# Decoder layer: GpSimd operations cut to 256 columns, TensorE's side jobs moved, experts and combination rewritten as one stage

### What is the reference?

```python
x = layernorm(x + gated_linear_attention(x))        # 16 heads
# cross attention: 16 heads of 16
qh, kh, vh = heads(x @ Wq.T), heads(ctx @ Wk.T), heads(ctx @ Wv.T)
attn = softmax(einsum('bnhc,bmhc->bhnm', qh, kh) * SCALE)
x = layernorm(x + (einsum('bhnm,bmhc->bnhc', attn, vh) @ Wo.T + bo))
# experts: each of 32 experts takes its top 8 tokens of every batch
probs = softmax(x @ gate_w.T + gate_b, axis=tokens)
vals, idx = top_k(probs, 8)                          # per batch and expert
merged = sum_k vals[k] * x[idx[k]]                   # (8, 32, 256)
h = gelu([merged, 1] @ w1)                           # w1: 32 x 257 x 1024
o = [h, 1] @ w2                                      # w2: 32 x 1025 x 256
out[idx[k]] += vals[k] * o                           # scatter back
x = layernorm(x + out)
```

### Which lines change?

The splitting into parts, the copies of x and the addition of bo are issued on GpSimd in pieces of 256 columns. Eight side jobs of the cross attention move to other steps, and within a step the value product now stands ahead of the projections and of the transposes of x. Experts and combination become one stage: its loops are unrolled, each group's output is spread to rows by products with a 0/1 table into PSUM instead of going through memory, the last w2 load is split in two, and the combination works on units of 256 tokens with four products on 32-row tiles; in 6 of the 16 units TensorE adds x in PSUM by an identity product.

```diff
-TAIL_STEPS = 18
+TAIL_STEPS = 30
-OUTPUTS, X1T, PROJECT_V1, PROJECT_Q, MERGE, PROJECT_O, NORM = 1, 0, 1, 2, 3, 5, 7
-PROJECT_K, X2T, COPY_X2, GATE, GATE_EXP, TOP8, TOP8_T, PICK, PICK_T = (7, 11), 9, 10, 11, 13, 14, 15, 16, 17
-PROJECT_V0 = 17
+OUTPUTS, X1T, PROJECT_V1, PROJECT_Q, MERGE, PROJECT_O, NORM = 1, 0, 1, 2, 4, 5, 7
+PROJECT_K, X2T, COPY_X2, GATE, GATE_EXP, TOP8, TOP8_T, PICK, PICK_T = (7, 12), 9, 10, 13, 15, 16, 17, 28, 29
+PROJECT_V0 = 20
@@ cross_attention, parts: split of K or Q
-        def parts(eng, ops, n, count):
+        def parts(eng, ops, n, count, pieces=1):
...
-            ops.tensor_tensor(high, r, zeros, ALU.add)
+            for c in range(pieces):
+                ops.tensor_tensor(cut(high, c), cut(r, c), zeros, ALU.add)
             eng.drain()
...
@@ TensorE, one step
+                    if now and s:
+                        pe.wait_ge(act_evac, CA_ACT.count(sec, b, ("s", s - 1, 1)) + 2)
+                        values(b, s - 1)
+                    elif prev and s == 0:
+                        pe.wait_ge(act_evac, CA_ACT.start[sec] + 2 + ((b - 1) * CA_ACT.per_batch if sec == "mid" else 0))
+                        values(b - 1, STEPS - 1)
                     if now and s == PROJECT_V1:
                         project_v(1)
...
                         if s == PROJECT_V0:
                             project_v(0)
-                    if now and s:
-                        pe.wait_ge(act_evac, CA_ACT.count(sec, b, ("s", s - 1, 1)) + 2)
-                        values(b, s - 1)
-                    elif prev and s == 0:
...
@@ GpSimd
             def add_bo(b):
-                nc.gpsimd.tensor_tensor(xb(b), xb(b), bo[:].unsqueeze(1).broadcast_to([P, G, D]), ALU.add
-                                        ).then_inc(bo_added, 1)
+                for g in range(G):
+                    last = nc.gpsimd.tensor_tensor(xb(b)[:, g], xb(b)[:, g], bo[:], ALU.add)
+                last.then_inc(bo_added, 1)
...
-                    parts(pool, nc.gpsimd, 2, b * 3 + 4)
+                    parts(pool, nc.gpsimd, 2, b * 3 + 4, pieces=4)
...
@@ experts_and_combine: loads
+            for j in range(BT):
+                rows = slice(E * j, E * (j + 1))
+                sp.dma_start(b2[rows], dram["w2"][:, F, :]).then_inc(c_loaded, 16)
+                for h in range(2):
+                    t0 = (BT * h + j) * T
+                    sp.dma_start(p8[rows, h, :], sh.p8_dram[:, t0:t0 + T]).then_inc(p_loaded, 16)
...
+            for c0 in range(2):
+                cs = slice(c0 * FC // 2, (c0 + 1) * FC // 2)
+                for j in range(EG):
+                    src = dram["w2"][n * EG + j, 0:F, :].rearrange("(p c) n -> p c n", c=FC)
+                    sp.dma_start(w2[n % 2][:, j, cs, :], src[:, cs, :]).then_inc(w2_part[c0], 16)
...
@@ TensorE
+            def pick_rows(n):
+                pe.wait_ge(o_evac, n + 1)
+                for h in range(2):
+                    for j in range(BT):
+                        last = nc.tensor.matmul(psS[E * j:E * (j + 1), h * D:(h + 1) * D],
+                                                pick[:, BT * h + j, E - EG - EG * n:2 * E - EG - EG * n], og[n % 2][:],
+                                                start=(n == 0 and h == 0), stop=(n == GROUPS - 1 and h == 1),
+                                                skip_group_check=True)
+                last.then_inc(picked, 1)
+            def add_x(u):
+                b, half, bank = unit(u)
+                for g in range(2):
+                    nc.tensor.matmul(bank[:, g * D:(g + 1) * D], sh.ident[:], sh.x[:, G * b + 2 * half + g, :],
+                                     start=(g == 0), stop=False, skip_group_check=True)
+            def combine(s):
+                for g in range(2):
+                    for j in range(BT):
+                        u = BT * s + j
+                        b, half, bank = unit(u)
+                        t0, rows = (2 * half + g) * P, slice(E * j, E * (j + 1))
+                        last = nc.tensor.matmul(bank[:, g * D:(g + 1) * D], p8[rows, b // BT, t0:t0 + P], oall[rows, b // BT, :],
+                                                start=(u not in X_BY_PE), stop=True, skip_group_check=True)
+                last.then_inc(full, 1)
...
@@ ScalarE
-                    nc.scalar.copy(og[n][:], psO[n][:, 0:D])
-                    act.drain().then_inc(o_evac, 1)
-                    for j in range(EG):
-                        act.dma_start(sh.o_dram[bass.ds(it * (2 * EG) + (EG * n + j), 1), :], og[n][BLK * j:BLK * j + B, :]
-                                      ).then_inc(o_saved, 16)
-
-                    act.wait_ge(o_saved, it * 128 + (n * 64 + 64 + 32))
+                nc.scalar.copy(og[n % 2][:], psO[n % 2]).then_inc(o_evac, 1)
...
@@ VectorE
+            for h in range(2):
+                nc.vector.tensor_tensor(oall[:, h, :], psS[:, h * D:(h + 1) * D], b2[:], ALU.add).then_inc(oall_ready, 1)
+            for u in range(UNITS):
...
+                if u not in X_BY_PE:
+                    nc.vector.tensor_tensor(y[:, u], src, sh.x[:, G * b + 2 * half:G * b + 2 * half + 2, :], ALU.add
                                             ).then_inc(summed, 1)
...
```

More of the change, by code:

```diff
@@ L1116, in cross_attention, with cut @@
         block = ctx.enter_context(nc.Block())
-        def parts(eng, ops, n, count):
+        def parts(eng, ops, n, count, pieces=1):
             eng.wait_ge(whole_ready, count)
+            def cut(t, c):
+                w = KV // pieces
+                if n < 2:
+                    return t[:, c * w:(c + 1) * w]
+                return t if pieces == 1 else t[:, c * w // T, c * w % T:c * w % T + w]
             if n < 2:
@@ L1126, in parts @@
                 r = R[:].rearrange("p (h t) -> p h t", h=2)
-            zeros = zero[:].broadcast_to([P, KV]) if n < 2 else zero[:].unsqueeze(2).broadcast_to([P, 2, T])
-            ops.tensor_tensor(high, r, zeros, ALU.add)
+            zeros = zero[:].broadcast_to([P, KV // pieces])
+            if n == 2 and pieces == 1:
+                zeros = zero[:].unsqueeze(2).broadcast_to([P, 2, T])
+            for c in range(pieces):
+                ops.tensor_tensor(cut(high, c), cut(r, c), zeros, ALU.add)
             eng.drain()
-            ops.tensor_tensor(r, r, high, ALU.subtract)
+            for c in range(pieces):
+                ops.tensor_tensor(cut(r, c), cut(r, c), cut(high, c), ALU.subtract)
             eng.drain()
-            ops.tensor_tensor(mid, r, zeros, ALU.add)
+            for c in range(pieces):
+                ops.tensor_tensor(cut(mid, c), cut(r, c), zeros, ALU.add)
             eng.drain()
-            ops.tensor_tensor(low, r, mid, ALU.subtract)
+            for c in range(pieces):
+                ops.tensor_tensor(cut(low, c), cut(r, c), cut(mid, c), ALU.subtract)
             eng.drain().then_inc(parts_ready, 1)
@@ L1404, in body @@
                             project_v(0)
-                    if now and s:
-                        pe.wait_ge(act_evac, CA_ACT.count(sec, b, ("s", s - 1, 1)) + 2)
-                        values(b, s - 1)
-                    elif prev and s == 0:
-                        pe.wait_ge(act_evac, CA_ACT.start[sec] + 2 + ((b - 1) * CA_ACT.per_batch if sec == "mid" else 0))
-                        values(b - 1, STEPS - 1)
                     if maxima:
@@ L1528, in body @@
                 if nxt:
-                    nc.gpsimd.tensor_tensor(xs[:], xb(b + 1), zero[:].unsqueeze(2).broadcast_to([P, G, D]), ALU.add
-                                            ).then_inc(xs_ready, 1)
+                    for g in range(G):
+                        last = nc.gpsimd.tensor_tensor(xs[:, g], xb(b + 1)[:, g], zero[:].broadcast_to([P, D]), ALU.add)
+                    last.then_inc(xs_ready, 1)
                     pool.drain()
@@ L1542, in body @@
                 if nxt:
-                    parts(pool, nc.gpsimd, 0, b * 3 + 5)
-                    parts(pool, nc.gpsimd, 1, b * 3 + 6)
+                    parts(pool, nc.gpsimd, 0, b * 3 + 5, pieces=4)
+                    parts(pool, nc.gpsimd, 1, b * 3 + 6, pieces=4)
             sections(pool, body)
@@ L1665, in _, with pick_table, experts_and_combine @@
             sections(dve, body)
-def experts(nc, sh, dram):
+UNITS = 2 * B
+BT = 4
+def pick_table():
+    q, c = np.arange(P)[:, None, None], np.arange(2 * E - EG)[None, None, :]
+    b = np.arange(B)[None, :, None]
+    return ((q % BLK == b) & (c == E - EG + q // BLK)).astype(np.float32).reshape(P, -1)
+def experts_and_combine(nc, sh, dram, out):
     with ExitStack() as ctx:
@@ L1681, in experts @@
         w2 = [t[:].rearrange("p (e c d) -> p e c d", e=EG, c=FC) for t in sh.w2]
+        y = sh.w1[0][:].rearrange("p (u g d) -> p u g d", u=UNITS, g=2)
         b1r, b1T = sb("b1r", [E, F]), sb("b1T", [P, FC, E])
@@ L1685, in experts, with unit, added_before @@
         og = [sb(f"og_{n}", [P, D]) for n in range(2)]
[L1686 to L1690, removed]
```

(182 more changed lines are left out.)

89 lines of the change are left out of this document (removed).

### What did one profiled run look like?

The page is one execution under the profiler, slowest core; times in us unless marked ns, Lnnn a source line. Parts: engine busy times, 40 slices in busy tenths (PEclk is TensorE's granted clock), DMA queues, the critical chain, the costliest instruction groups (busy, mean ns, idle before and its releaser), DMA issues. The chain is left out here.

```text
span 1976.7 us, 48744 instructions
## 1 busy us (share of the span) xinstructions
PE 1748.2 (88%) x19756; PEld 835.5 (42%) x19756; DVE 1258.2 (64%) x2425; ACT 861.0 (44%) x1036; POOL 545.4 (28%) x658
## 2 busy tenths in 40 slices
PE   6999999999985688989999999999999899976665
PEld 3666666666653133333423433433333333322324
DVE  6667767766743867778678668668677778810005
ACT  3334333433321155645456456446456455651213
POOL 3545564555435132140140140320320300000002
PEclk8999999999996599999999999999999999987675
DMA  6000000000001211202101111112012013246982
GB/s 234 3 3 4 3 3 3 3 3 3 3 3 46 78 41 49 70 8 68 47 26 49 47 50 37 35 50 66 6 50 70 1 61 124 87 171 249 422 360 99
DMA packets 60085, 135.21 MB, mean 68 GB/s; under 512 B 11120, under 2 KB 34192, under 8 KB 51696
## 3 DMA queue, kind: packets, MB, share of 16 engines
q1 hardware_dynamic: 55152, 127.90, 17.7%
q10 hardware_dynamic: 4736, 4.46, 0.7%
HBM read 89.20 MB, written 4.98 MB: 48 GB/s over the span
## 5 line engine op out<-in xcount | busy, mean ns | idle before, releaser
L1567 DVE TENSOR_REDUCE mx<-cpsV 128x1 f32<-128x512 f32 x1024 | 651.3, 684 | 232.8 <-PE cpsV L1270 217.4
L1471 ACT ACTIVATE w<-cpsA 128x1024 f32<-128x1024 f32 x512 | 496.3, 1021 | 378.7 <-PE cpsA L1338 378.6
L1270 PE MATMUL cpsV<-w 96*128 96x512 bf16 x1024 | 339.5, 403 | 65.8 <-DVE mx L1567 51.6
L1292 PE MATMUL cacc<-w 128*32 128x512 f32 x2048 | 282.4, 617 | 0.4 <-ACT w L1471 0.4
L1338 PE MATMUL cpsA<-w 99*128 99x512 bf16 x1024 | 278.2, 394 | 0.3
L1270 PEld LDWEIGHTS cpsV<-w 96*128 96x128 bf16 x1024 | 84.8, 99 | 380.7 <-DVE mx L1567 220.4
L1128 POOL TENSOR_TENSOR w<-w,zero 128x1024 bf16<-128x1024 f32 x21 | 39.7, 1892 | 647.0 <-ACTq L1444 647.0
L606 ACT COPY QK<-psA 128x1024 f32<-128x1024 f32 x64 | 64.8, 1013 | 228.4 <-PE psA L363 228.4
L1338 PEld LDWEIGHTS cpsA<-w 99*128 99x128 bf16 x1024 | 99.6, 100 | 130.2 <-issue 15.1
L714 POOL TENSOR_TENSOR VP<-V,VPF 128x128 f32<-128x128 f32 (+2 forms) x256 | 128.8, 534 | 41.4 <-PE psA L376 36.1
L363 PE MATMUL psA<-XT,wq 128*128 128x512 f32 x256 | 130.6, 634 | 4.7 <-issue 2.9
(11 more groups left out here) (214 smaller groups left out, 2361.8 us busy)
## 6 DMA issues: line engine op xcount, KB each, us to landing
w<-in_w SPq DMA_DIRECT2D x64, 1024.0 KB, 17.6
w<-w SPq DMA_DIRECT2D x192, 128.0 KB, 2.3
w<-w SPq DMA_DIRECT2D x192, 64.0 KB, 2.0
w<-in_ctxT SPq DMA_DIRECT2D x8, 1024.0 KB, 4.9
XT<-in_xT SPq DMA_DIRECT2D x8, 512.0 KB, 6.5
x_tok<-in_x SPq DMA_DIRECT2D x8, 512.0 KB, 10.2
out_y<-y ACTq DMA_DIRECT2D x8, 512.0 KB, 2.9
wq<-in_WqT SPq DMA_DIRECT2D x1, 1024.0 KB, 10.8
```

The source lines that it names most:

```text
L1270: nc.tensor.matmul(out, Qst[q // 2][0:ROWS, hh, g * P:(g + 1) * P], Kst[q // 2][0:ROWS, hh, half * BANK:(half + 1) * BANK], start=True, st ...
L1292: last = nc.tensor.matmul(acc[BLK * jj:BLK * (jj + 1), :], Vc[:, c, 4 * q + jj, :], Pr[:, (2 * s + jj // 2) % 4, (jj % 2) * T:(jj % 2 + 1) ...
L1471: nc.scalar.activation(Pr[:, (2 * s + pp) % 4, :], src, ACT.Exp, scale=CA_SCALE).then_inc(act_evac, 1)
L1567: nc.vector.tensor_reduce(mx[:, q % 2, row, k % 2:k % 2 + 1], full(m[k]), AX_X, ALU.max).then_inc(dve_evac, 1)
```

### How long did it take before?

| | before |
|---|---|
| median of 3 runs | 1978.41 us |
| profiled execution, its own time | 1978.7 us |
| its span in the profile | 1976.7 us |
| TensorE matmul busy | 1748.2 us (88%) |
| VectorE busy | 1258.2 us (64%) |
| ScalarE busy | 861.0 us (44%) |
| GpSimd busy | 545.4 us (28%) |
| mean granted TensorE clock | 0.924 |
| 758 to 908 us (cross attention): TensorE, VectorE, ScalarE, GpSimd busy | 139.97, 110.83, 83.24, 29.90 us |
| 1800 to 1900 us (experts): share of the DMA engines | 1.01 |

### Did it help?

New time over old: 0.9576, so faster.

The changed kernel takes 1895.66 us (median of 4 runs, 1894.31 to 1896.95), against 1979.71 us for the kernel before beside it: a ratio of 0.9576, 95% interval 0.9559 to 0.9593, or 84 us less. The profiled execution's span is 1892.4 us (before 1976.7 us).

The account below looks back on a forecast made before the run. TensorE was taken to set the cross attention's pace, 140 of 150 us busy. Savings of 18 us there and 11 us in the end stage, 29 us off 1978.4, gave 1949 us; predicted 1950 us, range 1934 to 1968.

Parts of the forecast that it names:

- the end stage's term: End stage: 9 us up to the first VectorE sum, 3 us in the eight batches, 1 us lost: 11 us.
- the term for the cross attention: Cross attention: shorter GpSimd operations and moved side jobs save 2 to 2.5 us a batch over eight batches: 18 us.
- the hold: Cross attention: 16-element VectorE operations held under 1.89 us GpSimd operations, two in a row, cost about 3.5 us a batch.
- Half of what is idle: Cross attention: the share of TensorE's idle time expected back, 2 to 2.5 us a batch.
- may fill some more of the gaps: Cross attention: moved projections, gate and side jobs fill more of TensorE's gaps; no size of its own given.
- The way to the other side: Cross attention: TensorE waits for ScalarE and VectorE in new places, 3 us a batch: 1990 us; slower 0.06.
- From the last output copy to the first VectorE operation: End stage: 10.4 us through memory become about 4 with pick products, two adds and a row-tiled burst.
- The way from the last value product to the last output copy: End stage: last output copy moves from 1928.71 to about 1926; the experts' start loses about 1 us.

### Why was the prediction wrong?

The forecast was 1950 us; 1895.7 us were measured. The direction was right, and so was the size of the end stage's term. The step that failed is the term for the cross attention, "I expect 2 to 2.5 us a batch from both, half of what is idle, over eight batches: 18 us", where "both" are the shorter GpSimd operations and the moved side jobs. It was mis-sized: that part gave about 71 us, the difference between 1966.8 us with the new end stage alone and 1895.7 us with everything.

The main cause. TensorE sets the pace of the cross attention, and twice a batch the chain of small VectorE operations that turns row maxima into a matrix ran under a 1.9 to 2.1 us GpSimd operation. A subtraction of 16 elements a partition was held to that operation's end, TensorE idled 2.3 to 2.6 us for want of a free buffer, and for some 5 us behind that the granted clock was about 0.5. In the kernel with the new end stage, cutting GpSimd's operations to 256 columns, with the side jobs in their old places, took 42.4 us off (1966.8 to 1924.4 us). Moving the side jobs and the value product took off the other 28.7 us. Of the 66.4 us won from the first to the last value product, 33.7 us were idle time of TensorE and 32.7 us its busy time, as the granted clock rose from 0.96 to 1.00.

Point by point:

- The prediction named the hold and sized it right: about 3.5 us of VectorE time a batch, measured 3.1 us. It took the two held operations to stand in a row; they stand in two chains some 40 us apart, and each stops TensorE by itself. It counted the hold as idle time only. It left out what follows the idle time, without giving a reason: in the kernel before the granted clock was 0.95 over the steady batches, and in the changed one it is 1.00. TensorE's busy time for the same work fell from about 122.9 to 118.6 us a batch. This is half of the 8 us that a batch lost. The 0.924 mean clock stood in the table of the page before, and stretches of 5 us at the longest waits would have shown 0.50.
- "Half of what is idle" was a guess, and worked out from too small a number. About 6 us of waits for the maxima's buffer a batch had been taken for nearly all idle time, but 140 us busy of 150 us, which the prediction also used, leave some 9 us idle a batch. Even half of 6 us is 3 us and not 2 to 2.5 us. Idle time fell from 9.1 to 5.4 us a batch, 3.8 us.
- It put the moves of the side jobs down as something that "may fill some more of the gaps". They are worth 19.8 us with everything else changed (1915.5 us with the old steps). With the old steps the clock stays near 1.00 and mostly short idle times are added, so this is another cost than the long stop behind a held chain. Before, gate and second K projection stood in one step. The new steps take them apart, and move the K split that follows the projection to behind the chain. Nine step numbers changed, not eight, and which of them does what is open.
- Pieces and placement overlap. Without the pieces, steps and order together took 46.4 us off (1966.8 to 1920.4 us); without steps and order, the pieces took 42.4 us; both took 71 us, not 89 us. That fits two collisions in a batch of which the new steps avoid one: with them and whole GpSimd operations one held chain a batch is left, with one wait of 3.1 us in place of two of 2.3 and 2.6 us, although VectorE still loses 2.9 us a batch to holds. From there, cutting only the four operations that split the projected Q takes 24.8 us off, all that the pieces give.
- The value product's new place gives nothing with the new steps (1892.9 us with the old order against 1895.7 us) and about 9 us with the old ones.
- The way to the other side, TensorE waiting 3 us a batch in new places, did not come: TensorE's new waits for ScalarE ahead of the scores sum to 10 us in seven batches, and the old ones, about as large, went.
- The end stage was forecast as 11 us, and the total is right partly by luck. From the last value product to the end it takes 211.2 us instead of 222.2 us, and alone it measured 12.9 us. Inside, misses offset each other. From the last output copy to the first VectorE operation 6.9 us were saved where 6.4 had been counted, behind that 5.6 us where 3 had been counted. The way from the last value product to the last output copy grew by 1.5 us where it should have shrunk by nearly 2 us.
- The first value product came 7 us earlier, which was not forecast. About 3 us of it were won while the first batch is split on VectorE: two 1024-column operations took 3.21 and 2.76 us under GpSimd's whole ones, and 1.59 us each under the pieces. What this start is worth is not settled, and likely little: with only the Q split cut it is at 697.3 us instead of 689.8 us, with the old order at 697.4 us, and the totals are 0.1 us and 2.8 us lower.

### What carries over to other kernels?

Where a chain of small VectorE operations feeds the engine that sets the pace, the length of each single GpSimd operation beside it matters more than their sum: here, with the side jobs in their old places, GpSimd became 50 us busier and the kernel 42 us faster from it. Count the stops and not only the held time: with the side jobs moved and GpSimd's operations whole, one held chain a batch stopped TensorE once instead of twice, with almost the same VectorE time lost. Cut, or move, only the operations that meet the chain; four of fourteen did all of it once the side jobs were moved. When idle time of TensorE is to be priced, look at the granted clock in the few us behind the longest waits and count both.

### What did the runs show of the hardware?

- A two-input VectorE operation of 0.17 us was held for up to 2.1 us, to the end of a GpSimd operation; with 256-column pieces it took 0.65 us at most, about one piece of GpSimd's. A cast of the same size, with one input, was held for up to 1.65 us and 0.60 us. The reductions from PSUM beside them were not slowed (655 to 694 ns in the kernel before).
- Four 256-column GpSimd operations take about 2.3 us where one of 1024 columns takes 1.9 us.
- Idle gaps of TensorE of 2.3 to 3.1 us were followed by several us at the lower clock, such as stretches of 5 us at 0.50 and 0.53 in the kernel before. Where the longest gap was 1.6 us, five of nine stretches of 100 us had a clock of 0.98. In the kernels whose longest wait for the maxima was 1.0 us or less the steady batches ran at 1.00; the stretch from 700 to 800 us had 0.98 in two of them. The Trainium skill, page "TensorE: Matmul & The Clock Gate", section "HAM oscillation — how this bites in real kernels", describes such a cycle of waiting, falling clock and slow restart for a kernel that waits for its loads; here the traces agree, with a held VectorE operation in the place of the load.
